# Attention: pair sums gathered by accumulating DMAs, and the values' copy on ScalarE

**Trace summary.** One profiled execution on the slowest core, in us unless ns is written; L12 is line 12 of the kernel. 1 busy time (PEld: TensorE's weight loads), 2 busy tenths in 40 slices (PEclk: granted clock), 3 DMA queues, 4 the chain that ended last, 5 costly groups with the idle time before them and its releaser, 6 DMA issues.

```text
span 2736.6 us, 37210 instructions
## 1 busy us (share of the span) xinstructions
PE 2522.2 (92%) x12650; PEld 1369.1 (50%) x12650; DVE 1873.7 (68%) x5684; ACT 968.7 (35%) x1878; POOL 1702.5 (62%) x1379
## 2 busy tenths in 40 slices
PE   7997999999999999989879998998989989988977
PEld 6885555555555555558544343333433433433333
DVE  4333777777777777725567777777777777777775
ACT  3221455555555555542022222222222222222222
POOL 1110566666666666666147777777777777777774
PEclk9997899999999999999899999999999999999999
DMA  6555021121211212042169999999999999999997
GB/s 208 175 161 136 19 54 37 44 47 37 54 37 37 54 37 51 6 177 102 45 250 386 419 419 419 410 412 414 403 418 411 414 413 405 415 412 412 398 419 289
DMA packets 195497, 647.02 MB, mean 236 GB/s; under 512 B 24600, under 2 KB 26136, under 8 KB 191704
## 3 DMA queue, kind: packets, MB, share of 16 engines
q0 software_dynamic: 147456, 536.94, 48.7%
q1 hardware_dynamic: 47856, 107.77, 13.5%
HBM read 610.48 MB, written 34.13 MB: 236 GB/s over the span
## 4 chain that ended last, share of the span: by engine, by line
PE 17%; POOL 14%; DVE 7%; DMA 7%; issue 6%; ACT 0%; POOLq 0%; DVEq 0%
POOL ring_all L1270 14%; PE ex_acc L1345 12%; DMA ring_all<-table,ex_idx 7%; DVE ring_all L1615 3%; PE ex_sim L1332 3%; PE ex_sim L1282 1%; DVE ex_pick L1574 1%; DVE ex_hot L1583 0%; DVE ex_hot L1580 0%; DVE ex_sel L1585 0%; PE ex_zp L1282 0%; PE ex_acc L1299 0%; PE ex_sim L1299 0%; PE ex_sim L1329 0%; ACT ex_diag L1432 0%
## 5 line engine op out<-in xcount | busy, mean ns | idle before, releaser
L1270 POOL DMA_INDIRECT ring_all<-table,ex_idx x1024 | 982.7, 960 | 400.3 <-issue 330.5
L1345 PE MATMUL ex_acc<-ring_all,ex_diag 128*128 128x512 f32 x2048 | 955.0, 624 | 137.9 <-ACT ex_diag L1432 137.9
L1615 DVE CUSTOM_DVE_ANT_0 ring_all<-ring_all,ex_xn 128x512 f32<-128x512 f32 x1024 | 642.0, 690 | 286.4 <-DMA ring_all<-table,ex_idx 285.8
L571 POOL TENSOR_TENSOR at_pc<-at_pf 128x1024 f32<-128x1024 f32 x256 | 609.3, 2380 | 324.0 <-ACT at_pf L722 323.9
L737 DVE TENSOR_REDUCE at_mpart<-at_m_ps 128x1 f32<-128x512 f32 x978 | 611.5, 683 | 221.8 <-PE at_m_ps L595 217.6
L1345 PEld LDWEIGHTS ex_acc<-ring_all,ex_diag 128*128 128x128 f32 x2048 | 407.3, 201 | 667.9 <-issue 618.0
L722 ACT ACTIVATE at_pf<-at_s_ps 128x1024 f32<-128x1024 f32 x512 | 496.4, 1021 | 449.7 <-PE at_s_ps L623 449.7
L1432 ACT ACTIVATE ex_diag<-ex_ident,ex_coef 128x128 f32<-128x128 f32 x1024 | 313.1, 388 | 298.5 <-DVE ex_coef L1636 288.0
L595 PE MATMUL at_m_ps<-at_ka,at_qa 100*128 100x512 f32 x978 | 378.5, 432 | 5.8 <-DVE at_mpart L742 1.5
L623 PE MATMUL at_s_ps<-at_qa,at_ka 102*128 102x512 f32 x1024 | 320.3, 399 | 0.3 <-ACT at_pf L722 0.2
L644 PE MATMUL at_o_ps<-at_pf,at_vs 128*32 128x256 f32 x4096 | 267.4, 384 | 0.0
(11 more groups left out here) (181 smaller groups left out, 1894.1 us busy)
## 6 DMA issues: line engine op xcount, KB each, us to landing
at_ka<-ka_d SPq DMA_DIRECT2D x96, 256.0 KB
ring_all<-table,ex_idx POOLq DMA_INDIRECT x1024, 6.4
at_qa<-qa_d SPq DMA_DIRECT2D x96, 128.0 KB
ao<-ctx_t SPq DMA_DIRECT2D x8, 1024.0 KB, 7.6
ka_d<-pj_hi SPq DMA_DIRECT2D x32, 256.0 KB, 3.0
ka_d<-pj_lo SPq DMA_DIRECT2D x32, 256.0 KB, 3.6
ao<-x SPq DMA_DIRECT2D x4, 1024.0 KB, 6.9
qa_d<-pj_hi SPq DMA_DIRECT2D x16, 256.0 KB, 2.0
```

The lines of the kernel that those rows point to most:

```text
L571: pool.tensor_tensor(pc[m % PC][:], pf[2 * m % PB][:], pf[(2 * m + 1) % PB][:], ALU.add).then_inc(pair_made, 1)
L1270: pool.indirect_dma_start(ring[g % RG][:, k, :], None, table, bass.IndirectOffsetOnAxis(ap=idx[t % 2][:, n:n + 1], axis=0),).then_inc(rows ...
L1345: last = pe.matmul(acc[u][:], diag[g % 2][k][:], ring[g % RG][:, k, D:EW], start=(g == 0 and k == 0), stop=(g == PH - 1 and k == TOPK - 1))
L1615: chain.mark(vec.tensor_tensor_reduce(down, down, xn[t % NB][:], 1.0, 0.0, ALU.mult, ALU.add, hid[g % 2][:, k:k + 1]))
```

**Starting point.**

- median of 3 runs: 2737.4 us (2734.85 to 2739.71)
- profiled execution, its own time: 2738.4 us
- its span: 2736.6 us
- PE (TensorE matmul) busy: 2522.2 us, 92%
- PEld (weight load) busy: 1369.1 us, 50%
- DVE (VectorE) busy: 1873.7 us, 68%
- ACT (ScalarE) busy: 968.7 us, 35%
- POOL (GpSimd) busy: 1702.5 us, 62%

**Task.**

```python
logits = jnp.einsum('bhqd,bhkd->bhqk', q, k) * SCALE
logits = logits + bias
attn = jax.nn.softmax(logits, axis=-1)
out = jnp.einsum('bhqk,bhkd->bhqd', attn, v)
out = out.transpose(0, 2, 1, 3).reshape(B, Tq, EMBED_DIM)
return out @ w_proj
```

**Change tried.** Pair sum 0 of a head goes into one of two new buffers, `many`. Pair sums 1 to 4 are made in `pc` buffers and added to it by DMAs with an add, issued by GpSimd, each after the one before has landed. TensorE multiplies `many` with the ones once, and pair sums 5, 6 and 7 by themselves: four ones products a head. There are three `pc` buffers in place of four, and the copy of the values goes from GpSimd to ScalarE.

```diff
@@ -447,15 +447,18 @@
         PB = 8
         PAIRS = STEPS // 2
         PAHEAD = PB // 2
-        PC = 4
+        PC = 3
+        ALONE = (5, 6, 7)
+        SUMMED = PAIRS - len(ALONE)
+        ORDER = (5, 6, 0, 7)
         KC = TK // CH
         NM = QT * KC
         MAX_END = 9
         TURN_MAX = MAX_END + 1
         FINISH = 4
-        MAKE_V = 1
+        MAKE_V = 6
         VALUES = {0: [(1, 7)], 2: [(0, 0), (0, 1)], 3: [(0, 2)], 4: [(0, 3)], 5: [(0, 4)], 6: [(0, 5)], 7: [(0, 6)]}
-        SUMS = {0: [(1, 5), (1, 6)], 1: [(1, 7)], 3: [(0, 0)], 4: [(0, 1)], 5: [(0, 2)], 6: [(0, 3)], 7: [(0, 4)]}
+        SUMS = {0: [(1, 5), (1, 6)], 1: [(1, 0), (1, 7)]}
         MB = 3
         ident = sb("ident", [P, P])
         ones = sb("ones", [P, DH])
@@ -464,6 +467,7 @@
         vs = [sb(f"vs{u}", [P, KT, DH]) for u in range(2)]
         pf = [sb(f"pf{u}", [P, TQ]) for u in range(PB)]
         pc = [sb(f"pc{u}", [P, TQ]) for u in range(PC)]
+        many = [sb(f"many{u}", [P, TQ]) for u in range(2)]
         rt = [sb(f"rt{u}", [P, QT, DH]) for u in range(2)]
         mpart = [sb(f"mpart{u}", [P, QT, KC]) for u in range(2)]
         mrow = sb("mrow", [P, QT])
@@ -489,6 +493,7 @@
         av_done = sem("av_done")
         pair_made = sem("pair_made")
         sum_done = sem("sum_done")
+        added = sem("added")
         out_taken = sem("out_taken")
         dve = sem("dve")
         LOADS = 7
@@ -519,6 +524,18 @@
 
                 self.n += 1
                 return self.base + self.n, (self.n - 1) % MB
+
+        def pair_index(j, m):
+
+            return j * (PAIRS - 1) + m - 1
+
+        def pair_tile(j, m):
+
+            return many[j % 2] if m == 0 else pc[pair_index(j, m) % PC]
+
+        def sum_count(j, m):
+
+            return j * len(ORDER) + ORDER.index(m) + 1
 
         EARLY = (NM, NM - 2 * MAX_END)
         BEFORE = sum(EARLY) // 2 + 1
@@ -560,27 +577,41 @@
         def _(pool):
             pool.memset(ones[:], 1.0).then_inc(ones_made, 1)
 
-            def make_v(i, u):
-                pool.tensor_copy(vs[u % 2][:],
-                                 v_all[:, bass.ds(i, 1), :, :].rearrange("p o k d -> p (o k) d")).then_inc(v_made, 1)
+            def room(j, m):
+
+
+                if m == 0:
+                    if j >= 2:
+                        pool.wait_ge(sum_done, sum_count(j - 2, 0))
+                    return
+                if pair_index(j, m) < PC:
+                    return
+                i, k = divmod(pair_index(j, m) - PC, PAIRS - 1)
+                if k + 1 in ALONE:
+                    pool.wait_ge(sum_done, sum_count(i, k + 1))
+                else:
+                    pool.wait_ge(added, 16 * (i * (SUMMED - 1) + k + 1))
 
             def add_pair(j, m):
 
                 pool.wait_ge(exp_done, j * STEPS + 2 * m + 4)
-                pool.wait_ge(sum_done, j * PAIRS + m + 1)
-                pool.tensor_tensor(pc[m % PC][:], pf[2 * m % PB][:], pf[(2 * m + 1) % PB][:],
+                room(j, m)
+                pool.tensor_tensor(pair_tile(j, m)[:], pf[2 * m % PB][:], pf[(2 * m + 1) % PB][:],
                                    ALU.add).then_inc(pair_made, 1)
+
+            def add_to_many(j, m):
+
+
+                pool.wait_ge(pair_made, j * PAIRS + m + 1 + PAHEAD)
+                wait_count(pool, added, 16 * (j * (SUMMED - 1) + m - 1))
+                pool.dma_start(many[j % 2][:], pair_tile(j, m)[:], accum_op=ALU.add).then_inc(added, 16)
 
             def head(j):
                 for m in range(PAIRS):
                     add_pair(j, m)
-                    if m == MAKE_V and 0 < j < NHEAD - 1:
-
-                        pool.wait_ge(av_done, j * STEPS + PB)
-                        make_v(j + 1, j + 1)
-
-            make_v(0, 0)
-            make_v(1, 1)
+                    if 0 < m < SUMMED:
+                        add_to_many(j, m)
+
             for j in range(NHEAD):
                 head(j)
 
@@ -647,9 +678,12 @@
 
             def sums(j, m):
 
-                pe.wait_ge(pair_made, j * PAIRS + m + 1 + PAHEAD)
+                if m == 0:
+                    pe.wait_ge(added, 16 * (j + 1) * (SUMMED - 1))
+                else:
+                    pe.wait_ge(pair_made, j * PAIRS + m + 1 + PAHEAD)
                 for s in range(QB):
-                    last = pe.matmul(into(1, s), ones[:], quarter(pc[m % PC], s),
+                    last = pe.matmul(into(1, s), ones[:], quarter(pair_tile(j, m), s),
                                      start=False, stop=(m == PAIRS - 1))
                 last.then_inc(sum_done, 1)
 
@@ -704,16 +738,24 @@
                 head(j, ring)
             values(NHEAD - 1, STEPS - 2)
             values(NHEAD - 1, STEPS - 1)
-            for m in range(PAIRS - 3, PAIRS):
+            for m in ORDER:
                 sums(NHEAD - 1, m)
 
         @block.scalar
         def _(act):
             act.nop().then_inc(exp_done, 2)
 
+            def make_v(i):
+                act.activation(vs[i % 2][:].rearrange("p k d -> p (k d)"),
+                               v_all[:, i, :, :].rearrange("p k d -> p (k d)"), ACT.Copy).then_inc(v_made, 1)
+
             def head(j):
                 for n in range(STEPS):
                     N = j * STEPS + n
+                    if n == MAKE_V and 0 < j < NHEAD - 1:
+
+                        act.wait_ge(av_done, j * STEPS + PB)
+                        make_v(j + 1)
                     act.wait_ge(s_full, N + 1)
 
                     act.wait_ge(av_done, N + 1)
@@ -721,6 +763,8 @@
                         act.wait_ge(pair_made, j * PAIRS + n // 2 + 1)
                     act.activation(pf[n % PB][:], s_ps[n % 2][:], ACT.Exp).then_inc(exp_done, 1)
 
+            make_v(0)
+            make_v(1)
             for j in range(NHEAD):
                 head(j)
 
@@ -729,7 +773,6 @@
             vec.nop().then_inc(m_free, MB)
             vec.nop().then_inc(av_done, PB)
             vec.nop().then_inc(pair_made, PAHEAD)
-            vec.nop().then_inc(sum_done, PC)
             vec.nop().then_inc(out_taken, 1)
 
             def maximum(u, k, use, bank):
@@ -768,7 +811,7 @@
 
             def take_output(j, chain):
 
-                vec.wait_ge(sum_done, j * PAIRS + PAIRS + PC)
+                vec.wait_ge(sum_done, (j + 1) * len(ORDER))
                 vec.wait_ge(av_done, j * STEPS + STEPS + PB)
                 chain.mark(vec.transpose(ao[:, j, :, :].rearrange("p q d -> p (q d)"), o_ps[:, 0:QW]))
                 chain.mark(vec.transpose(rt[j % 2][:].rearrange("p q d -> p (q d)"), o_ps[:, QW:2 * QW]))
```

**Forecast.** TensorE was taken to bound the heads: 28.6 us less 2.4 for four ones products, 26.2 to 26.7 us with GpSimd's DMA waits, 60 to 76 us off, less a little for the loads: 2677 us, range 2655 to 2800.

**After the run.** The edit cost 1.3% of the run time.

The change made the kernel slower: 2774.4 us median (2764.4 to 2779.9, 4 runs) against 2737.5 us, a ratio of 1.0131, 95% interval [1.0096, 1.0166]. The loss is 37 us; the forecast was a gain of 60 us.

A forecast was written before the change was run, and what follows sets the result against it.

The forecast's parts named there:

- the time of a link in the chain of DMAs: GpSimd, each head: five adds 11.9 us, one issue 1.0, and three times the time from issue to landing.
- the meeting with the loads: Attention heads: once a head, loads of 1.2 MB share the engines with the accumulating DMAs, costing "a little" of the gain.
- the last two heads: End of the attention: no term of their own; 2.4 us saved a head was counted over all 32 heads.
- what a ones product saves: TensorE, attention: 0.594 us each, four fewer a head, 2.4 us a head, 76 us over 32 heads.
- The landing time: Accumulating DMAs of 512 KB: issue to landing 4.4 to 4.6 us on average, the accumulate's second read unpriced.
- the prediction's own margin: GpSimd's DMA waits: issue to landing must stay under 4.4 us for the full gain, under 5.2 us for any.
- the four pairs that ScalarE may run ahead: Pair buffers in a head: with this lead, uneven delivery inside a head costs TensorE little.
- the copy of the values on ScalarE: ScalarE, each head: ample room for the added copy of 0.60 us beside 16.3 us of exponentials.
- VectorE had room: VectorE, each head: 32 reduces take 21.9 us and stay under the head's 26.2 us.
- its strongest way to be slower: Accumulating DMAs land only after 6 us or more: GpSimd needs 30.9 us a head, kernel about 2812 us; slower overall 0.34.

**Why the prediction was wrong.**

The prediction was a gain of 60 us by this sum: TensorE, which bounds the attention, loses four of a head's eight ones products (pair sum times the matrix of ones, for the denominators) at 0.594 us each; GpSimd keeps up, since the time from issue to landing of each accumulating DMA, three of which stand in its way each head, would be 4.4 to 4.6 us. Measured was a loss of 37 us, 2774.4 us against 2737.5. Four terms of that sum failed: the time of a link in the chain of DMAs, the meeting with the loads, the last two heads, and what a ones product saves.

**The main cause.** GpSimd issues the four DMAs of a head in order, and each adds into the same buffer, so each waits until the one before has landed. Three turns from issue to issue of 5.03 us each, with the adds around them, make 28.0 to 28.4 us a head even when nothing disturbs it. That is hardly less than the 28.7 us that TensorE needed before, so the work taken from TensorE bought next to nothing; what then turned the tie into a loss are the meeting with the loads and the last two heads, below. It is shown by two runs: with the same four DMAs a head going into two sums in turn, so that each waits only for the one two back, the kernel took 2686 us, 88 us less than the changed kernel and 52 us less than before; with plain copies of the same size in place of the accumulating DMAs, landing in 2.9 us in place of 4.5, it took 2687 us (that run leaves additions out of the denominators).

**The landing time was met, in part by luck; the length of a link was not.** That 512 KB land in about 4.4 us was met: 4.5 us median. But the figure came from halving the way between plain transfers of 8 and 1024 KB on SyncE's queue, with the add priced at nothing. A plain copy of 512 KB took 2.9 us, and the add brought 1.6 more: two errors that cancelled. The step that failed is the sum that took it for the length of a link: 12.9 us for five adds and an issue outside the turns, and 3 x 4.5, made 26.4 us a head, where 28.0 to 28.4 were measured. The turn from issue to issue is 5.03 us and not the 4.5 to landing, which is 3 x 0.53 = 1.6 us a head: GpSimd's next issue comes half a microsecond behind the landing. The other 0.4 us, in heads that have them, are small waits (0.30 us ahead of the first DMA, 0.37 ahead of the last add) and slightly longer adds, less what the issue took under its 1.0 us. By the prediction's own margin a link of 4.4 us gave the full gain and one of 5.2 none, so half a microsecond per link, three times a head, took nearly all of it. The Trainium skill, page "DMA: Bandwidth & Descriptors", section "Anatomy of one DMA — SWDGE (gpsimd) path", puts a DMA of GpSimd's queue at about 2.0 us plus bytes over 436 GB/s, an estimate of 3.2 us for 512 KB. The plain copy here landed in 2.9 us, a little under it; the accumulating one, in 4.5 us, is not in line with it.

**The meeting with the loads was mis-sized.** It was put down as "a little"; it cost about 26 us. Loads of 1.2 MB for a later head can start while a head's last accumulating DMA is in flight, which then lands after up to 8.8 us, and GpSimd's last add of the head stands for its buffer. Heads were 29.4 us apart on average and up to 33.4, where undisturbed ones took 28.0 to 28.4. With the loads issued two steps later the kernel took 2752.5 us, and with about a twelfth of their bytes (that run computes on other data) 2752.4 us; both took some 26 us out of the heads, 903 us from the first exponential to the last in place of 929.5, and 22 us off the total. GpSimd was saturated, so the four pairs that ScalarE may run ahead gave nothing back here.

**The last two heads were left out.** The prediction took all 32 heads alike, bound by TensorE. In the last two TensorE has hardly any row maxima left to make, and before they took 23.1 and 19.6 us; in the changed kernel GpSimd's chain kept them at 28.9 and 28.2, which is 14.4 of the 37 us. Most of it shows behind the last exponential, where GpSimd is still behind by one DMA in flight, one to issue, and three adds: 15.2 us to the last reciprocal in place of 5.1. The loss of 37 us thus adds up from some 27 us for the meeting with the loads and 14 for the last two heads, less some 4 that the chain without the meeting (28.5 us a head with the loads later, against 28.7) gained in the 29 heads ahead of them. TensorE stands idle for 6.9 us there, and the granted clock is 0.66 on average over the last 15 us, half speed for part of the stretch (1.2 GHz in place of 2.4).

**TensorE's saving was overrated.** The busy time of a ones product, 0.594 us for its group of instructions, promised 76 us over 128 products. Where TensorE bound (two sums in turn), heads went from 28.7 to 26.8 us, 1.9 us or 0.47 us a product, and the exponentials of all heads from 902.9 to 845.5 us, 57 us less. Here the busy time of a group of products was more than what leaving it out gave.

**What held.** TensorE bound the attention before; the copy of the values on ScalarE costs nothing (alone, the kernel took 2736.8 us against 2736.8); VectorE had room (busy 81 of 100 us in the changed kernel). The engine and the wait that the prediction feared were the right ones: its strongest way to be slower was a landing of 6 us or more, and 2812 us. But the usual landing was 4.5 us; the loss came without that premise.

**What stays open.** With three accumulating DMAs a head the kernel took 2729.7 us, where 2680 to 2700 had been expected. The overrated product and the end of the last head account for part; some 0.4 us a head (27.7 measured, 28.7 less three products of 0.47 us expected) are unaccounted. VectorE held in its row maxima, below, is a candidate, not tested. Nor is it known why an accumulating DMA of the changed kernel's 33.0 us head landed only after some 6 us, before the loads had begun.

**To carry to other kernels.**

Cost a chain of dependent DMAs by the interval from issue to issue, not by the time to landing, and compare the sum of the in-order engine's adds, issues and waits with the bound engine's time per turn: here 5.03 against 4.5 us, three times a head, turned a gain into a loss. Where the adds need not be one chain, accumulate into two buffers in turn: here the same DMAs then no longer held the heads, and a loss of 37 us became a gain of 52. Work that moves off the bound engine has to be finished after the last turn too, so price the last turns by themselves, where the bound engine may have less to do, and look where in time the other transfers start.

**What the runs showed of the hardware.**

An add in the DMA made 512 KB from buffer to buffer land in 4.5 us in place of 2.9, and its issue on GpSimd take 0.86 us in place of 0.57.

A tiny VectorE instruction, `tensor_scalar` on 128 x 8, took 0.16 us before and on average 1.72 us in the changed kernel (41.3 us for 24). A row of VectorE's, and one of GpSimd's at the same time:

```profile
599.93 2.43 DVE L796 TENSOR_SCALAR at_mx<-at_mrow 128x8 fp32r<-128x8 f32 x1
```

```profile
599.66 2.65 POOL L599 TENSOR_TENSOR at_pc<-at_pf 128x1024 f32<-128x1024 f32 x1
```

VectorE's ends at 602.36 us, GpSimd's add at 602.31: it was held until the add was over. By the Trainium skill, page "SBUF — State Buffer", section "Who interferes with whom", `tensor_scalar` can enter a mode in which it shares a port pair with GpSimd, and the one that issues first keeps it for its whole instruction; the trace agrees. Before, none of the 32 overlapped one of GpSimd's adds, and each took 0.16 us or hardly more. In the changed kernel GpSimd is the bound and hardly waits for exponentials, so the held instruction was not what set the time. With two sums in turn GpSimd was as busy (84.5 of 100 us), but all of these instructions save one again fell beside its adds, and took 0.16 us.
